# A decoder block on one core: first weights in places of their own, and another order of the first stage

## Chip, core and metric
One core of a Trainium2 chip runs the kernel. The metric is the time of one execution in device microseconds; lower is better. TensorE multiplies matrices into PSUM (eight banks of 128 x 512 float32), VectorE, ScalarE and GpSimd work on tiles of 128 partitions, and SyncE issues the DMAs. Each engine runs its own list of instructions strictly in order and waits on semaphores for the others.

## What is computed
A decoder block on x of 8 batches x 128 tokens x 512, all float32. `_layernorm` has no gain or bias.

```python
attn = jnp.einsum('ds,td->st', w1, w2) * sparse_mask            # 512 x 512
y = jnp.einsum('bds,st->bdt', layernorm(x), attn) + b2
x = x + gelu(y)                                                 # first stage
q, k, v = layernorm(x) @ wq, ctx @ wk, ctx @ wv                 # 32 query, 8 key/value heads of 128
x = x + softmax(rope(q) @ rope(k).T / sqrt(128) + mask) @ v @ wo
x = x + (silu(lora_w1(n)) * lora_w3(n)) @ lora_w2               # n = layernorm(x), hidden 1376
```

## The kernel before
Every float32 product is made of three float32r products: each operand is a high part (a cast) and a low part (value minus high part), and the helper `three` (L256 to L260) issues high x high, high x low, low x high. So every tile that TensorE reads is made twice: ScalarE casts the high part, VectorE or GpSimd subtracts to get the low part.

**Stream of chunks.** Weights and context come as 96 chunks of 128 x 512 (256 KB). Chunks 0 to 7 are w1 and w2 in turn, 8 to 15 the transposed context, 16 to 26 the weights of the first pair of heads (k, four q, two v, four o), and so on. SyncE loads them into a ring of four places (`RING`); chunk c waits until the low part of chunk c - 4 is made. ScalarE makes the high parts, VectorE the low parts of chunks 0 to 7, and GpSimd those of the rest, one after the other.

**First stage.** TensorE multiplies w1 by w2 in four steps k (each wants chunks 2k and 2k+1) into four banks; VectorE multiplies by the sparse mask, and the result `at` is split into parts. For each batch b, x is normalised (norm 1), transposed by TensorE into bank 4 or 5, split into `xT_h` (ScalarE) and `xT_l` (VectorE), and mixed: 12 matmuls with `at` and one for the bias, into bank 6 or 7. ScalarE takes the GELU, GpSimd adds it to x (the residual), VectorE takes the statistics (`norm_stats`), GpSimd the power -1/2, VectorE normalises (norm 2), and TensorE transposes again. The transpositions of both norms go in one written order, `turns_a`, whose place decides the bank and the waits: transposition i waits for the low part of i - 2. A loop over b (0 to 10, on each engine) interleaves these: norm 2 of a batch runs `LAG` = 3 steps behind its mixing.

**First projections.** Seven tiles (`early_tiles`, 12 matmuls each, a K or a Q head for half of the tokens) are projected inside the last steps; each is rotated by three VectorE instructions (`rope`) and one GpSimd add (`add_rope`). Then come 64 slots (a head group of a batch each). Slot 0 starts with the scores, which want tiles 0 to 4. The tiles 0 to 4 are of the first half of the tokens, 5 to 9 of the second; a Q tile wants the transposed norm 2 of all four batches of its half.

**In the loop over b before**, ScalarE's list is: splits, chunks, GELU; GpSimd's: (first two steps a power for two x batches), residual b, power of norm 2, chunks, adds; VectorE's: normalisation of norm 2, a rotation, splits, normalisation of norm 1, statistics.

Of the kernel before, what the change touches and what calls it, by code (L numbers as in the profile page):

```python
# [87 lines left out]
def decoder_block(nc, stream, x, mask, consts, spmask, b2, w1q, w3q, w2q, a_cols, bg_rows, bu_rows,  # L88
                  a2_cols, b2_rows, out):
    with ExitStack() as ctx:  # L90
# [15 lines left out]
        nmean = sb(ctx, "nmean", [P, B])  # L106
        shift = sb(ctx, "shift", [P, B])
# [23 lines left out]
        stg = sb(r2, "stg", [P, RING, 512])  # L131
        cT_h = sb(r2, "cT_h", [P, KC, TOK], F32R)
# [92 lines left out]
        in_stg = [sem(f"in_stg{r}") for r in range(RING)]  # L225
        chunk_hi, chunk_lo, wlo = sem("chunk_hi"), sem("chunk_lo"), sem("wlo")
        agg, vepd, powd, xnd = sem("agg"), sem("vepd"), sem("powd"), sem("xnd")
# [42 lines left out]
        def chunk_dst(c):  # L270

            if c < CH_A:
                hi, lo = (w2_h, w2_l) if c % 2 else (w1_h, w1_l)
                return hi[:, c // 2], lo[:, c // 2]
            if c < CH0:
# [11 lines left out]
        def chunk_src(c):  # L287

            src = stg[:, c % RING, :]
            if c >= CH0 and place_of(c)[1][0] == "v":  # L290
                return src.rearrange("p (k c) -> p k c", k=KC)
            return src
# [15 lines left out]
        turns_a = [(1, 0), (1, 1)]  # L308
        for b in range(B + LAG):
            turns_a += [(1, b + 2)] * (b + 2 < B) + [(2, b - LAG)] * (b >= LAG)  # L310
# [3 lines left out]
        early_tiles = {B - 1: [0], B: [1, 2], B + 1: [3, 4], B + 2: [5, 6]}  # L314
        PRE = 4

        def early_chunks(b):

            rest, steps = CH0 + CH_EVEN - CH_A - PRE, B + LAG - 1
            return range(CH_A + PRE + rest * min(b, steps) // steps,  # L320
                         CH_A + PRE + rest * min(b + 1, steps) // steps)
# [40 lines left out]
        def _(sp):  # L362
            def load_chunk(c, turn=None, src=None):
                if c >= RING:

                    if c - RING < CH_A:
                        sp.wait_ge(wlo, c - RING + 1)
                    else:
                        sp.wait_ge(chunk_lo, at(c - RING - CH_A + 1, RING, turn))
                sp.dma_start(stg[:, c % RING, :], stream[c] if src is None else src)\  # L370
                  .then_inc(in_stg[c % RING], 16)

            for c in range(RING):
                load_chunk(c)
            sp.dma_start(cst[:], consts).then_inc(in_cst, 16)
            for b in range(2):
                sp.dma_start(xres[:, b, :], x[b]).then_inc(in_x[b], 16)
            for c in range(RING, CH_A):
                load_chunk(c)
            sp.dma_start(b2_raw[:], b2).then_inc(in_b2, 16)  # L380
            for b in range(2, 4):
                sp.dma_start(xres[:, b, :], x[b]).then_inc(in_x[b], 16)
            sp.dma_start(spm[:], spmask.rearrange("(m p) t -> p m t", p=P)).then_inc(in_spm, 16)
            for b in range(4, B):
                sp.dma_start(xres[:, b, :], x[b]).then_inc(in_x[b], 16)
            sp.dma_start(maskq[:], mask.rearrange("b q k -> q b k")).then_inc(in_mask, 16)
            for c in range(CH_A, 4 * RING):
                load_chunk(c)
            with sp.Fori(0, (NCH - 4 * RING) // RING) as turn:
                for r in range(RING):  # L390
                    place = sp.snap(turn * RING + (4 * RING + r))
                    load_chunk(4 * RING + r, turn, stream[bass.ds(place, 1)].rearrange("a p n -> (a p) n"))
# [26 lines left out]
        def _(pe):  # L419
# [5 lines left out]
            for k in range(KC):  # L425
# [9 lines left out]
            def transpose_a(norm, b):  # L435
                i = place_a[norm, b]
                pe.wait_ge(xnd, i + 1)
# [7 lines left out]
            def project(t, turn):  # L445

                half, e = t // TE, t % TE
                g = half // 2

                pe.wait_ge(chunk_lo, at(first_chunk(g) + e - CH_A + 1, CPT, turn))  # L450
# [13 lines left out]

            pe.wait_ge(in_cst, 16)
            transpose_a(1, 0)
            transpose_a(1, 1)


            for b in range(B + LAG):  # L470
                if 0 < b and b + 2 < B:
                    transpose_a(1, b + 2)
                if b >= LAG:
                    transpose_a(2, b - LAG)
                if b < B:
                    pe.wait_ge(tr_lo, place_a[1, b] + 1)
                    if b >= 2:
                        pe.wait_ge(gel, b - 1)
                    cols = slice(b * S, (b + 1) * S)
                    for k in range(KC):  # L480
                        if b == 0:
                            pe.wait_ge(at_lod, k + 1)
                        three(pe, ps[:, 6 + b % 2, :], xT_h[:, k, cols], xT_l[:, k, cols],
                              at_h[:, k, :], at_l[:, k, :], k == 0, False)
                    if b == 0:
                        pe.wait_ge(b2_lo, 1)
                        pe.wait_ge(b2_rest, 1)
                    pe.matmul(ps[:, 6 + b % 2, :], ones[:], b2_s[:], start=False, stop=True)\
                      .then_inc(ymm, 1)
                if b == 0:  # L490
                    transpose_a(1, 2)
# [4 lines left out]
            def transpose_c(b):  # L496
                pe.wait_ge(xnd, len(turns_a) + b + 1)
# [171 lines left out]
        def _(act):  # L669
            def chunk(c, turn=None):  # L670

                act.wait_ge(in_stg[c % RING], at(16 * (c // RING + 1), 16 * CPT // RING, turn))
# [30 lines left out]
            for m in range(KC):  # L703
# [8 lines left out]

            split_a(1, 0)
            split_a(1, 1)
            for c in range(CH_A, CH_A + PRE):
                chunk(c)
            for b in range(B + LAG):
                if b + 2 < B:
                    split_a(1, b + 2)
                if b >= LAG:  # L720
                    split_a(2, b - LAG)
                for c in early_chunks(b):
                    chunk(c)
                if b < B:
                    act.wait_ge(ymm, b + 1)
                    if b >= 2:
                        act.wait_ge(x1d, b - 1)
                    act.activation(yb[:, b % 2, :], ps[:, 6 + b % 2, :], ACT.Gelu).then_inc(gel, 1)
# [8 lines left out]
            def norm_c(b):  # L737
                act.wait_ge(powd, B // 2 + B + 1 + b)
                act.activation(shift[:, b:b + 1], nmean[:, b:b + 1], ACT.Copy, scale=rstd[:, 2, b:b + 1])\
                   .then_inc(shifted, 1)  # L740
                act.wait_ge(shifted, b + 1)
# [4 lines left out]
                act.activation(xn3[:, b % 2, :], xres[:, b, :], ACT.Identity, bias=shift[:, b:b + 1],  # L746
                               scale=rstd[:, 2, b:b + 1]).then_inc(xnd, 1)
# [150 lines left out]
        def _(dve):  # L898
            def norm_stats(norm, b):

                i = norm * B + b
# [6 lines left out]
                if norm == 2:  # L908
                    dve.tensor_scalar(nmean[:, b:b + 1], mv[:, norm, b, 0:1], -1.0, None, ALU.mult)
# [3 lines left out]
            def apply_norm(dst, norm, b):  # L913
                return dve.tensor_scalar(dst, xres[:, b, :], mv[:, norm, b, 0:1],
# [487 lines left out]
```

## Time and profile before

| | us |
|---|---|
| median of 3 runs (lowest, highest) | 725.23 (725.17, 725.58) |
| the profiled execution | 726.06 |
| its span on the core | 723.94 |
| TensorE busy in the span | 703.9 (97%) |
| VectorE, ScalarE, GpSimd busy | 489.6, 308.6, 353.4 |

The span is from the first to the last instruction of one profiled execution. Matmuls overlap in the engine and their ends are modelled, so a full TensorE shows as busy without being at its peak. "Granted clock" is TensorE's: 1.00 is 2.4 GHz, 0.50 is 1.2 GHz. The busy share of an engine says little about a stage in which engines wait for each other in turn; there the timeline and what ended each wait are to be read.

### The profile page before, as it was taken

The page shows a single profiled execution, that of the slowest core. Times are in us where ns is not written, and L with a number is a line of the kernel's source. Part 1 is how long each engine was busy: PE and PEld are TensorE (multiplying, and loading weights), DVE is VectorE, ACT ScalarE, POOL GpSimd, SP SyncE. Part 2 cuts the span into 40 slices and gives each one's busy share as a digit, 9 for nine tenths or more (in the row PEclk, how much of TensorE's full clock was granted, in tenths as well). Part 3 has the DMA queues.
Part 4 walks back from the last instruction along what each step waited for, and adds up shares of the span by engine and source line. Part 5 has one row for each costly group of instructions (what it writes and reads, how often), then busy time and mean ns, then how long its engine had stood idle before and what let it go on. Part 6 is the DMA issues. An engine that isn't in the chain of part 4 may idle for free. (4 is left out here: it accounts for less than half of the span.)

```text
span 723.9 us, 11822 instructions
## 1 busy us (share of the span) xinstructions
PE 703.9 (97%) x3634; PEld 585.3 (81%) x3634; DVE 489.6 (68%) x1293; ACT 308.6 (43%) x917; POOL 353.4 (49%) x300
## 2 busy tenths in 40 slices
PE   8799999999999999999999999999999999899997
PEld 6677888888888888888888888888888887676674
DVE  5877766666666566667656666676666567779865
ACT  5553234343534342434343434343444336875431
POOL 1698634353546243536452425464444243577633
PEclk9899999999999999999999999999999999999999
DMA  8533111111111100101120011121100006000011
GB/s 294 183 87 88 43 32 30 31 43 30 45 45 43 30 29 29 43 29 44 43 58 16 29 29 43 29 57 47 43 18 27 1 1 199 1 1 1 0 59 58
DMA packets 19630, 35.50 MB, mean 49 GB/s; under 512 B 2635, under 2 KB 3659, under 8 KB 19587
## 3 DMA queue, kind: packets, MB, share of 16 engines
q1 hardware_dynamic: 19587, 35.01, 15.9%
q8 instruction: 17, 0.28, 0.2%
q14 instruction: 26, 0.21, 0.1%
HBM read 32.91 MB, written 2.10 MB: 48 GB/s over the span
## 5 line engine op out<-in xcount | busy, mean ns | idle before, releaser
L1247 POOL TENSOR_TENSOR pr<-pr,rc 128x512 f32<-128x512 f32 x64 | 66.6, 1041 | 293.8 <-DVE rc L1072 293.8
L754 ACT CAST pT_h<-ps 128x512 fp32r<-128x512 f32 x64 | 37.5, 585 | 240.9 <-PE ps L526 240.9
L1024 DVE TENSOR_TENSOR pT_l<-ps,pT_h 128x512 fp32r<-128x512 f32 x64 | 44.3, 692 | 104.6 <-ACT pT_h L754 104.5
L258 PE MATMUL ps<-wo_h,o_h 128*128 128x512 f32 x256 | 106.5, 416 | 1.2 <-DVE o_l L1036 1.0
L1218 POOL TENSOR_TENSOR qr<-qr,rot 128x512 f32<-128x512 f32 x80 | 102.6, 1290 | 9.9 <-DVE rot L978 9.9
L258 PE MATMUL ps<-xT_h,wq_h 128*128 128x512 f32 x256 | 104.1, 407 | 0.8 <-DVE rot L978 0.7
L794 ACT ACTIVATE pr<-pr,nmx 128x128 f32<-128x128 f32 x256 | 99.7, 393 | 11.9 <-DVE nmx L1053 11.9
L260 PE MATMUL ps<-xT_h,wq_l 128*128 128x512 f32 x256 | 100.3, 392 | 0.0
L260 PE MATMUL ps<-wo_h,o_l 128*128 128x512 f32 x256 | 100.2, 391 | 0.0
L259 PE MATMUL ps<-wo_l,o_h 128*128 128x512 f32 x256 | 100.2, 391 | 0.0
L259 PE MATMUL ps<-xT_l,wq_h 128*128 128x512 f32 x256 | 99.7, 390 | 0.0
L515 PEld LDWEIGHTS ps<-qr 128*128 128x128 f32 x512 | 66.9, 191 | 5.2
L515 PE MATMUL ps<-qr 128*128 128x128 f32 x512 | 67.4, 274 | 0.0
L975 DVE TENSOR_TENSOR qr<-ps,cst 128x512 f32<-128x512 f32 x80 | 55.3, 691 | 14.1 <-PE ps L260 13.1
L1053 DVE CUSTOM_DVE_ANT_0 pr<-ps,maskq 128x128 f32<-128x128 f32 x256 | 58.5, 284 | 3.2 <-issue 3.2
L258 PEld LDWEIGHTS ps<-wo_h,o_h 128*128 128x128 f32 x256 | 48.2, 188 | 11.2 <-DVE o_l L1036 2.6
L260 PEld LDWEIGHTS ps<-wo_h,o_l 128*128 128x128 f32 x256 | 48.1, 188 | 11.0
L260 PEld LDWEIGHTS ps<-xT_h,wq_l 128*128 128x128 f32 x256 | 48.0, 188 | 10.4
L258 PEld LDWEIGHTS ps<-xT_h,wq_h 128*128 128x128 f32 x256 | 48.3, 189 | 10.0 <-issue 1.8
L977 DVE TENSOR_TENSOR rot<-ps,cst 64x512 f32<-64x512 f32 x80 | 55.4, 693 | 1.1
L978 DVE TENSOR_TENSOR rot<-ps,cst 64x512 f32<-64x512 f32 x80 | 54.7, 684 | 1.1
L259 PEld LDWEIGHTS ps<-wo_l,o_h 128*128 128x128 f32 x256 | 48.4, 189 | 8.3 <-issue 0.2
(156 smaller groups left out, 1516.2 us busy)
## 6 DMA issues: line engine op xcount, KB each, us to landing
stg<-in_stream SPq DMA_DIRECT2D x96, 256.0 KB, 2.6
xres<-in_x SPq DMA_DIRECT2D x8, 256.0 KB, 6.9
out<-ost SPq DMA_DIRECT2D x8, 256.0 KB, 2.1
spm<-in_spmask SPq DMA_DIRECT2D x1, 1024.0 KB, 7.8
g_raw<-in_w1q SPq DMA_DIRECT2D x1, 688.0 KB, 4.6
g_raw<-in_w3q SPq DMA_DIRECT2D x1, 688.0 KB, 6.3
bg_raw<-in_bg_rows SPq DMA_DIRECT2D x1, 516.0 KB, 7.8
bu_raw<-in_bu_rows SPq DMA_DIRECT2D x1, 516.0 KB, 9.2
```

Source lines behind the costliest of these rows:

```text
L258: pe.matmul(dst, a_hi, b_hi, start=first, stop=False)
L259: pe.matmul(dst, a_hi, b_lo, start=False, stop=False)
L260: return pe.matmul(dst, a_lo, b_hi, start=False, stop=last)
L515: mm = pe.matmul(scores[:, n % 2, h, :], qr[:, n // 4 % 2, 1 + h, cols], qr[:, n // 4 % 2, 0, cols], start=True, stop=True)
L794: last = act.activation(pr[:, n % 2, h, :], pr[:, n % 2, h, :], ACT.Exp, bias=nmx[:, n % 2, h:h + 1], scale=-1.0, accum_out=rs[:, n % 2, h ...
L975: dve.tensor_tensor(qr[:, half % 2, e, :].rearrange("p (b s) -> p b s", b=4), src, table(0, DK, cosT), ALU.mult)
L977: dve.tensor_tensor(dst[0:h], src[h:DK], table(h, DK, sinT), ALU.mult)
L978: dve.tensor_tensor(dst[h:DK], src[0:h], table(0, h, sinT), ALU.mult).then_inc(rope_mul, 1)
L1024: dve.tensor_tensor(pT_l[:], ps[:, 4, :], f(pT_h[:]), ALU.subtract).then_inc(pT_lod, 1)
L1053: last = dve.tensor_tensor_reduce(pr[:, n % 2, h, :], scores[:, n % 2, h, :], maskq[:, b, :], -1.0, HIGHEST, ALU.add, ALU.min, nmx[:, n % ...
L1218: pool.tensor_tensor(qr[:, half % 2, e, :], qr[:, half % 2, e, :], rot[:, t % 2, :], ALU.add)\
L1247: pool.tensor_tensor(pr[:, n % 2], pr[:, n % 2], rc[:, n % 2, :].rearrange("p (h a) -> p h a", a=1) .to_broadcast([P, HG, P]), ALU.mult).t ...
```

## The change
- **Own places for the first weights**: chunks 4 to 7 go into `first_w`, which lies over `cT_h`. They no longer wait for the ring. ScalarE's cast of chunk 8, the first that writes `cT_h`, waits for all low parts of the weights. DMAs are reordered: all weights, constants, x0, x1, the bias, x2, the sparse mask, then the rest.
- **Order of chunks**: the context's halves are streamed even ones first, then the five weights of tiles 0 to 4, then the odd halves (`stream_of`); `chunks_by` spreads them over the steps.
- **TensorE**: the transpositions of batches 0 and 1 stand ahead of the last product of the weights; batches 0 and 1 are mixed together, k by k; in each step the mixing comes ahead of the transpositions; the mixing uses the banks 6, 7, 0, 1 in turn.
- **Norm 1 of batches 2 to 7** is made by ScalarE (a shift and an activation) instead of VectorE, with a negated mean from VectorE. Powers of norm 1 are made one by one instead of in pairs.
- **Lists of VectorE, ScalarE and GpSimd** in the loop are in a new order.

```diff
+        r3 = ExitStack()
+        first_w = sb(r3, "first_w", [P, CH_A - RING, 512])
+        r3.close()
         cT_h = sb(r2, "cT_h", [P, KC, TOK], F32R)
...
-        early_tiles = {B - 1: [0], B: [1, 2], B + 1: [3, 4], B + 2: [5, 6]}
-        PRE = 4
+        early_tiles = {6: [0], 7: [1], 8: [2], 9: [3, 4], 10: [5, 6]}
+        chunks_by = {0: 0, 1: 1, 2: 2, 3: 3, 4: 4, 5: 6, 6: 9, 7: 11, 8: 12, 9: 15, 10: CH_CTX + CH_EVEN}
...
+            return range(CH_A + chunks_by[b - 1], CH_A + chunks_by[b])
+
+        early_order = ([CH_A + 2 * k for k in range(KC)] + [CH0 + e for e in range(TE)]
+                       + [CH_A + 2 * k + 1 for k in range(KC)])
...
+        y_bank = [6, 7, 0, 1]
...
SyncE
+                elif c >= CH_A:
+                    sp.wait_ge(wlo, c - CH_A + 1)
...
TensorE
+            for k in range(KC - 1):
+                weight_product(k)
             pe.wait_ge(in_cst, 16)
             transpose_a(1, 0)
             transpose_a(1, 1)
+            weight_product(KC - 1)
+            for k in range(KC):
+                pe.wait_ge(at_lod, k + 1)
+                for b in range(2):
+                    if k == 0:
+                        pe.wait_ge(tr_lo, place_a[1, b] + 1)
+                    mix(b, k)
+                if k == 1:
+                    transpose_a(1, 2)
+            transpose_a(1, 3)
...
+            for b in range(3, B + LAG):
+                if b < B:
+                    mix_all(b)
+                if b + 2 < B:
                     transpose_a(1, b + 2)
+                transpose_a(2, b - LAG)
                 for t in early_tiles.get(b, []):
                     project(t, None)
...
ScalarE
+                if c == CH_A:
+                    act.wait_ge(wlo, CH_A)
...
+            def norm_a(b):
+                i = place_a[1, b]
+                act.wait_ge(powd, powers(0, b))
+                act.wait_ge(tr, i - 1)
+                apply_norm(xn[:, i % 2, :], 0, b).then_inc(xn_act, 1)
...
+            for b in range(3, B + LAG + 1):
+                if b <= B:
+                    gelu(b - 1)
+                if b + 1 < B:
+                    split_a(1, b + 1)
+                if b - 1 >= LAG:
+                    split_a(2, b - 1 - LAG)
                 if b + 2 < B:
+                    norm_a(b + 2)
+                if b < B + LAG:
+                    for c in early_chunks(b):
+                        chunk(c)
...
VectorE
+            for b in range(2, B + LAG + 1):
+                if LAG <= b < B + LAG:
                     norm_a(2, b - LAG)
+                if b + 1 < B:
+                    split_a(1, b + 1)
+                if b - 1 >= LAG:
+                    split_a(2, b - 1 - LAG)
+                for t in early_tiles.get(b - 1, []):
                     rope(t, None)
+                if b + 3 < B:
+                    stats_x(b + 3)
+                if b - 2 < B:
+                    dve.wait_ge(x1d, b - 1)
+                    norm_stats(1, b - 2)
...
GpSimd
+            for b in range(2, B + LAG + 1):
+                if b + 3 < B:
+                    inverse(0, b + 3)
+                if b - 1 < B:
+                    residual(b - 1)
+                if b - 2 < B:
+                    inverse(1, b - 2)
+                for t in early_tiles.get(b - 1, []):
                     add_rope(t, None)
+                if b < B + LAG:
+                    for c in early_chunks(b):
+                        chunk(c)
```

In the text below "power (2,b)" is `inverse(1, b)`, the power for norm 2 of batch b, "power x(b)" is `inverse(0, b)`, and "(1,b)" or "(2,b)" is the transposition or split of a batch for norm 1 or 2.

## Rows read from the trace of the kernel before
**Rows 1.** Windows: length, busy (x) of PE, PEld, DVE, ACT, POOL, clock, DMA share, GB/s.
```profile
5.60:22.60 17.00, 12.42 (x57) 9.71 (x57) 13.74 (x29) 9.78 (x17) 2.22 (x2) 0.98 1.01 340
22.60:28.31 5.71, 5.71 (x13) 4.34 (x14) 4.95 (x11) 2.48 (x4) 4.23 (x4) 0.50 0.37 124
29.34:80.79 51.45, 47.58 (x227) 37.39 (x225) 40.09 (x74) 21.56 (x39) 43.07 (x39) 1.00 0.31 87
81.00:723.90 642.90, 632.87 (x3316) 528.71 (x3314) 429.46 (x1178) 271.97 (x854) 302.19 (x251) 1.00 0.12 36
```
**Rows 2.** Timeline, TensorE and ScalarE: start, us, line, out<-in, [idle before <-releaser].
```profile
22.60 0.79 PE L258 MATMUL ps<-at_h,xT_h 128*128 128x512 f32 x1 [2.92 <-DVE xT_l L929]
...
30.18 0.60 ACT L728 ACTIVATE yb<-ps 128x512 f32<-128x512 f32 x1
...
50.98 0.48 PE L258 MATMUL ps<-at_h,xT_h 128*128 128x512 f32 x1
...
53.80 0.39 PE L488 MATMUL ps<-b_s,ones 128*128 128x512 f32 x1
...
80.79 1.05 PE L515 MATMUL ps<-qr 128*128 128x128 f32 x8
```
**Rows 3.** Timeline, VectorE: the first statistics and the first use of the mask.
```profile
8.66 0.69 DVE L904 BATCH_NORM_STATS2 stats<-xres 128x6 f32<-128x512 f32 x1 [0.35 <-DMA xres<-in_x]
...
18.20 0.69 DVE L951 TENSOR_TENSOR atf<-ps,spm 128x512 f32<-128x512 f32 x1 [0.40 <-DMA spm<-in_spmask]
```
**Rows 4.** Windows of 1 us around TensorE's two stops (columns as in rows 1).
```profile
12.00:13.00 1.00, 0.00 (x0) 0.00 (x0) 0.96 (x4) 0.92 (x3) 0.51 (x1) 1.00 0.94 348
...
22.00:23.00 1.00, 0.40 (x1) 0.40 (x2) 1.00 (x2) 0.31 (x1) 0.00 (x0) 0.50 1.06 388
```
**Rows 5.** Groups by form, 0 to 81 us: busy, mean ns of one, idle before.
```profile
L904 DVE BATCH_NORM_STATS2 stats<-xres 128x6 f32<-128x512 f32 x16 | 11.0, 688 | 0.9 <-POOL xres L1231 0.5 <-DMA xres<-in_x 0.4
L929 DVE TENSOR_TENSOR xT_l<-ps,xT_h 128x512 fp32r<-128x512 f32 x16 | 11.0, 690 | 8.7 <-ACT xT_h L710 8.7
...
L1231 POOL TENSOR_TENSOR xres<-xres,yb 128x512 f32<-128x512 f32 x8 | 10.5, 1310 | 3.0 <-ACT yb L728 2.8
...
L975 DVE TENSOR_TENSOR qr<-ps,cst 128x512 f32<-128x512 f32 x7 | 4.8, 686 | 3.1 <-PE ps L260 3.1
...
L1204 POOL TENSOR_TENSOR wv_l<-stg,wv_h 128x512 fp32r<-128x512 f32 x2 | 2.6, 1284 | 0.0
```
**Rows 6.** Norm 3 in the tail: groups of ScalarE, and VectorE's negation from the timeline.
```profile
L746 ACT ACTIVATE xn<-xres,shift,rstd 128x512 f32<-128x512 f32 x8 | 6.5, 817 | 0.3
...
L739 ACT ACTIVATE shift<-nmean,rstd 128x1 f32<-128x1 f32 x8 | 2.4, 294 | 2.2 <-POOL rstd L1263 2.2
...
612.47 0.15 DVE L909 TENSOR_SCALAR nmean<-mv 128x1 f32<-128x1 f32 x1
```
**Rows 7.** Timeline: normalisations on VectorE, and GpSimd's instruction at the same time.
```profile
49.97 0.55 DVE L914 TENSOR_SCALAR xn<-xres,mv,rstd 128x512 f32<-128x512 f32 x1
...
52.66 0.55 POOL L1235 TENSOR_TENSOR rstd<-vep,cst 128x1 f32<-128x1 f32 x1
53.17 1.28 POOL L1204 TENSOR_TENSOR wq_l<-stg,wq_h 128x512 fp32r<-128x512 f32 x1
...
53.77 0.97 DVE L914 TENSOR_SCALAR xn<-xres,mv,rstd 128x512 f32<-128x512 f32 x1
...
70.93 1.62 DVE L914 TENSOR_SCALAR xn<-xres,mv,rstd 128x512 f32<-128x512 f32 x1
...
70.97 1.29 POOL L1218 TENSOR_TENSOR qr<-qr,rot 128x512 f32<-128x512 f32 x1 [2.09 <-DVE rot L978]
```
**Rows 8.** DMA issues (count, KB, median us to landing); one load and its use, timeline.
```profile
stg<-in_stream SPq DMA_DIRECT2D x96, 256.0 KB, 2.6
...
54.62 0.33 SPq L370 DMA_DIRECT2D stg<-in_stream  x1
...
58.01 0.62 ACT L685 CAST wo_h<-stg 128x512 fp32r<-128x512 f32 x1 [1.42 <-DMA stg<-in_stream]
```

More of the change, by code:

```diff
@@ L378, in _ @@
-            for c in range(RING, CH_A):
-                load_chunk(c)
[L380 to L385, printed above, removed]
+            load_x(0)
+            load_x(1)
+            sp.dma_start(b2_raw[:], b2).then_inc(in_b2, 16)
@@ L386, in _ @@
+            load_x(2)
+            sp.dma_start(spm[:], spmask.rearrange("(m p) t -> p m t", p=P)).then_inc(in_spm, 16)
+            for b in range(3, 6):
+                load_x(b)
+            for c in range(CH_A, CH_A + RING):
+                load_chunk(c)
+                if c < CH_A + 2:
+                    load_x(c - CH_A + 6)
             sp.dma_start(maskq[:], mask.rearrange("b q k -> q b k")).then_inc(in_mask, 16)
-            for c in range(CH_A, 4 * RING):
+            for c in range(CH_A + RING, 6 * RING):
@@ L423, in _, with weight_product @@
                 pe.matmul(ps[:, 7, 0:P], idle[:], idle[:], start=True, stop=True)
-            for k in range(KC):
+            def weight_product(k):
                 pe.wait_ge(chunk_hi, 2 * k + 2)
@@ L436, in transpose_a @@
                 i = place_a[norm, b]
-                pe.wait_ge(xnd, i + 1)
+                pe.wait_ge(*made_by(norm, b))
                 if i >= 2:
@@ L463, in project, with mix, mix_bias, mix_all @@
                 mm.then_inc(tile_mm, 1)
+            def mix(b, k):
+                cols = slice(b * S, (b + 1) * S)
+                three(pe, ps[:, y_bank[b % 4], :], xT_h[:, k, cols], xT_l[:, k, cols],
+                      at_h[:, k, :], at_l[:, k, :], k == 0, False)
+            def mix_bias(b):
+                pe.matmul(ps[:, y_bank[b % 4], :], ones[:], b2_s[:], start=False, stop=True).then_inc(ymm, 1)
+            def mix_all(b):
+                pe.wait_ge(tr_lo, place_a[1, b] + 1)
+                if b >= 4:
+                    pe.wait_ge(gel, b - 3)
+                for k in range(KC):
+                    mix(b, k)
+                mix_bias(b)
+            for k in range(KC - 1):
+                weight_product(k)
             pe.wait_ge(in_cst, 16)
@@ L467, in _ @@
             transpose_a(1, 1)
-            for b in range(B + LAG):
-                if 0 < b and b + 2 < B:
-                    transpose_a(1, b + 2)
[L473 to L491, printed above, removed]
+            weight_product(KC - 1)
+            for k in range(KC):
+                pe.wait_ge(at_lod, k + 1)
+                for b in range(2):
+                    if k == 0:
+                        pe.wait_ge(tr_lo, place_a[1, b] + 1)
+                    mix(b, k)
+                if k == 1:
+                    transpose_a(1, 2)
+            transpose_a(1, 3)
+            pe.wait_ge(b2_lo, 1)
+            pe.wait_ge(b2_rest, 1)
+            mix_bias(0)
+            mix_bias(1)
+            mix_all(2)
+            transpose_a(1, 4)
+            for b in range(3, B + LAG):
+                if b < B:
+                    mix_all(b)
+                if b + 2 < B:
+                    transpose_a(1, b + 2)
+                transpose_a(2, b - LAG)
                 for t in early_tiles.get(b, []):
@@ L702, in _, with split_at @@
                .then_inc(b2_rest, 1)
-            for m in range(KC):
+            def split_at(m):
                 act.wait_ge(attd, m + 1)
@@ L713, in _ @@
+            def norm_a(b):
[3 more added lines that the diff above has]
+                apply_norm(xn[:, i % 2, :], 0, b).then_inc(xn_act, 1)
             split_a(1, 0)
             split_a(1, 1)
-            for c in range(CH_A, CH_A + PRE):
-                chunk(c)
-            for b in range(B + LAG):
-                if b + 2 < B:
[L719 to L728, printed above, removed]
+            split_at(0)
@@ L899, in norm_stats @@
             def norm_stats(norm, b):
-                i = norm * B + b
+                i = place_s[norm, b]
                 if i >= 2:
```

231 lines of the change are left out of this document (124 added, 107 removed).

## The prediction
> **What bounds the kernel now.** I read the windows first. After 81 us TensorE is busy 632.87 of 642.90 us, so nothing can be won or lost there except by moving its start; the stretch before it holds gaps [rows 1]. The product of the two first weights and the first mixing (5.60 to 22.60) has TensorE busy 12.42 of 17.00 us, the first mixing takes 5.71 us because the granted clock is 0.50, and from 29.34 to 80.79 the engine is busy 47.58 of 51.45 us. Then the timeline: the attention loop begins with the scores of slot 0 at 80.79, the first GELU at 30.18, and the first mixing starts after 2.92 us of waiting [rows 2]. The time of the kernel moves by what the 80.79 moves by, since behind it TensorE has no room. The change also touches the tail (semaphore counts, where the small product of norm 3 stands), at a cost of nothing: the instructions and their order on each engine stay.
>
> **The start.** The change gives weights 4 to 7 their own room, so they no longer wait for the ring, and puts them ahead of the constants and x. The queue moved 340 GB/s in 5.60 to 22.60 [rows 1]. x0 now has 1.05 MB more ahead of it: 1.05/0.34 = 3.1 us, so its statistics start at 8.66 + 3.0 = 11.7 instead of 8.66 [rows 3]. Two statistics (2 x 1.08), the power (0.55, bare) and the first normalisation (0.55) end near 15.0; two transpositions of 0.41 follow, and the fourth product of the weights starts at 15.9, an idle TensorE of about 1 us before it. Its first column is out near 16.8. The sparse mask has 0.26 MB less ahead of it, so it lands at about 17.3 against 18.2 [rows 3]. From there VectorE's list is: mask, mask, low half 0, split (1,1), mask, low half 1, mask, low half 2, statistics of x3, low half 3, nine steps of 0.61 and one of 1.15: low half 0 is done at 19.4, low half 3 at 24.2. TensorE mixes batches 0 and 1 together, k by k (6 matmuls, 1.4 us, per k), 19.4 to 25.8, transposes (1,3), adds the biases, and the first GELU starts at 27.1, against 30.18. 2.7 us of that is the clock: with waits of 1 us and less I expect the granted clock to stay at 1.00. A stop of that kind at 12 to 13 us left it there; it fell near 22, when TensorE had stood since 22.60 - 2.92 = 19.68 [rows 2, 4]. So 3.1 us are won up to here.
>
> **The loop over steps.** TensorE's own work for a step is a mixing (50.98 to its 13th matmul at 53.80, so 3.0 us) and two transpositions (0.8), together 3.8 us [rows 2]. What other engines do decides. Units [rows 5]: VectorE split 0.61 from start to start, statistics 1.08 with their two small instructions; a rotation's three 0.69 instructions 2.13; GpSimd residual add 1.26 from start to start, low half of a chunk 1.27, power 0.55 [rows 7]; ScalarE cast 0.6 [rows 8]. The six normalisations that move cost ScalarE 0.29 + 0.82 = 1.15 us each [rows 6], hidden: ScalarE is busy 21.56 of 51.45 us [rows 1]. They add a negation to each statistics on VectorE, 0.15 us of which half lies beside the next instruction [rows 6]: 1.15 in all.
> The change also queues the head of each step differently. GpSimd now does: power of x(b+3), residual b-1, power (2,b-2), chunks. VectorE does: normalisation (2,b-3), splits, statistics of x(b+3), statistics (2,b-2). So GpSimd's residual stands behind a power that waits for statistics, which stand behind a normalisation that waits for GpSimd's last power. Nothing of TensorE is in this ring. It costs 2.3 (power, residual, power) + normalisation + 2 splits 1.22 + statistics 1.15 + 0.15 of signals.
> The price of the normalisation is the open cost. Bare it takes 0.55 us (49.97) [rows 7]. Whenever it meets a GpSimd tensor operation it ends 0.29 us after that one: 53.77 + 0.97 = 54.74 against 53.17 + 1.28, and 70.93 + 1.62 = 72.55 against 70.97 + 1.29 [rows 7]. In the new order it is released by a power whose successor on GpSimd is always ready (a chunk in steps 2 to 6, a rotation's add or chunk later), so it starts together with it, as at 70.93. I take 1.54 for it, with 0.55 as the other end. The ring is then 6.3 us, against TensorE's 3.8.
> By the Trainium skill (SBUF — State Buffer, Who interferes with whom) whichever of the two starts first holds the shared pair of ports for its whole instruction; taken by the displayed starts, the normalisation at 70.93 came first and would have been done in 0.55, where the row has 1.62. So the page's rule, if VectorE came first, gives the second rival below, and the row speaks against it.
>
> The walk, each time the end of a GpSimd power unless named. Residual 0 follows the GELU, 27.7 to 29.0. Power x5 starts 29.0; x6 starts 34.65 (only one split in that step); x7 starts 40.9. Power (2,2) ends 43.2. Step 5 has no x, but statistics (2,3) stand behind two splits: power (2,3) ends 47.6. Then GpSimd is full: two chunks and a residual, power (2,4) 52.0; three chunks, residual, power (2,5) 57.9; rotation add, two chunks, residual, power (2,6) 63.8. Behind it VectorE: normalisation 1.46, split 0.61, rotation 2.13, statistics 1.08, so power (2,7) ends 69.75. GpSimd goes on with a rotation add and chunks 20, 21, 22: 74.8.
> Here a second queue bites. Chunk 26 goes into the ring place of chunk 22, so its load starts at 75.0 and lands after 2.6 us, the median; one that ScalarE waited for took 3.4 (issued 54.62, used 58.01) [rows 8]: 77.6 to 78.4. ScalarE's list has the chunks of step 10 ahead of its split of (2,7). It therefore casts chunk 26 to 78.2 and ends the split at 78.8, VectorE ends the low part at 79.6, and project 6, which needs it, runs 79.7 to 82.45 (12 matmuls of 0.23). Slot 0 begins at about 82.5. TensorE waits meanwhile, 62.8 to 65.3, 71.6 to 74.0 and 76.8 to 79.7; the one extra PSUM pair for the mixing hides nothing there.
> Sum: 3.1 us won up to the first GELU, 4.8 lost from there (55.4 us instead of 50.6), so 82.5 against 80.79, +1.7. The profiled execution took 726.06 us with a span of 723.94; the median of the runs is 725.23, 0.8 below it. I apply the difference to the median: **727.0 us**. What the start costs either way (x0, the mask, 1 us each) and the landing (0.8) give 725.3 to 728.5 for this case.
>
> **Rivals.**
> 1. *The clock falls (slower).* TensorE stands 2.9 us ahead of project 6. In the trace it stood for 2.92 us up to 22.60, and the granted clock fell to 0.50 at the end of that and stayed there for 13 matmuls, 5.71 us instead of 3.0 [rows 1, 2, 4]. Ahead of project 6 this falls on work with no slack behind it: +2.7 to 3, so 730.0. It decides once the wait is as long as that one; waits of 2.4 us earlier are hidden by the ring. By the Trainium skill (TensorE: Matmul & The Clock Gate, What's actually happening) the slow clock is the state of an idle array, which would make 730 the likelier end of the two; the trace has one such fall only.
> 2. *The normalisations aren't held up.* Four of them are on the chain ((2,0), (2,1), (2,2), (2,6)), 1.0 us each: 82.5 - 4.2 = 78.3, so 722.8. For it: signals may come late enough for GpSimd to be between instructions, as in half of the present ones. Against it: 70.93.
> 3. *The stage does what the change says.* TensorE alone after 26.8: six mixings 18.0, twelve transpositions 4.9, seven projections 19.3, some 0.7 of gaps: slot 0 at 69.7, 714.1. For it: every engine has room on average (GpSimd 43.07 of 51.45) [rows 1]. Against it: the ring and ScalarE's queue, which averages don't show.
>
> **How the numbers follow.** Forecast 0.45, rival 1 0.23, rival 2 0.22, rival 3 0.10. The measurement tells 0.2%, 1.45 us, from no change. Faster (below 723.8): all of rival 3, most of rival 2 (0.19), 0.03 of the forecast, 0.32. Slower (above 726.7): rival 1 and 0.26 of the forecast, 0.49. Within: 0.19. The range 720.5 to 730.8 leaves out rival 3 and the ends of rival 1. Forecast and rivals lie on both sides; the likeliest one's own range is 725.3 to 728.5.
>
> **What would show it.** First GELU near 27; no 0.50 clock before 30; every VectorE normalisation of the second norm at 1.3 to 1.6 us; GpSimd idle ahead of the powers of x6 and x7; ScalarE idle ahead of chunk 26 on a DMA, with the cast of (2,7) right behind it; slot 0 at 82.5. Wrong if normalisations take 0.55, if that cast comes before chunk 26 lands, or if the scores start before 80.

## The result and the profile after

The changed kernel takes **728.73 us** (median of 6, 727.87 to 731.37), the kernel before beside it 725.2 (6, 724.35 to 726.37). The ratio is 1.0059, interval 1.0047 to 1.0071: slower by 0.6%. The forecast was 727.0 us. The profiled execution of the changed kernel took 731.37 us (span 729.6), so it is the slowest of the six, 2.6 above the median.

**The start.** The windows of the changed kernel, columns as in [rows 1]:

```profile
5.60:22.60 17.00, 15.73 (x71) 12.22 (x72) 14.20 (x29) 11.30 (x19) 1.26 (x2) 1.00 1.05 364
...
26.62:80.33 53.71, 43.87 (x198) 34.86 (x197) 41.06 (x73) 26.03 (x48) 43.64 (x42) 0.93 0.27 74
80.33:85.59 5.26, 5.26 (x13) 4.15 (x14) 1.87 (x3) 0.68 (x2) 3.36 (x3) 0.50 0.67 191
85.59:729.60 644.01, 633.36 (x3317) 529.10 (x3315) 429.60 (x1178) 272.16 (x854) 302.03 (x250) 1.00 0.12 36
```

TensorE is busy 15.73 of the first 17 us instead of 12.42, and the last row is again full. The lines of the timeline that answer to [rows 2, 3]: first statistics, first use of the mask, first mixing, first GELU.

```profile
11.19 0.69 DVE L1008 BATCH_NORM_STATS2 stats<-xres 128x6 f32<-128x512 f32 x1 [0.32 <-DMA xres<-in_x]
...
16.88 1.28 DVE L1037 TENSOR_TENSOR atf<-ps,spm 128x512 f32<-128x512 f32 x2
...
19.00 0.50 PE L263 MATMUL ps<-at_h,xT_h 128*128 128x512 f32 x1 [0.18 <-DVE at_l L1042]
...
26.62 1.09 ACT L791 ACTIVATE yb<-ps 128x512 f32<-128x512 f32 x2
```

The first GELU comes 3.56 us sooner than in the trace of the kernel before. How much of that is the new order, and how much the clock, is told under e11_places_only.

**The loop.** GpSimd's timeline, then VectorE's, each to be read with what was waited for:

```profile
28.60 0.55 POOL L1318 TENSOR_TENSOR rstd<-vep,cst 128x1 f32<-128x1 f32 x1
...
34.20 0.55 POOL L1318 TENSOR_TENSOR rstd<-vep,cst 128x1 f32<-128x1 f32 x1 [2.03 <-DVE vep L1014]
...
40.38 0.55 POOL L1318 TENSOR_TENSOR rstd<-vep,cst 128x1 f32<-128x1 f32 x1 [2.62 <-DVE vep L1014]
...
42.66 1.26 POOL L1310 TENSOR_TENSOR cT_l<-stg,cT_h 128x512 fp32r<-128x512 f32 x1
```

```profile
42.73 1.48 DVE L1023 TENSOR_SCALAR xn<-xres,mv,rstd 128x512 f32<-128x512 f32 x1 [1.42 <-POOL rstd L1318]
...
69.92 1.50 DVE L1023 TENSOR_SCALAR xn<-xres,mv,rstd 128x512 f32<-128x512 f32 x1 [0.67 <-POOL rstd L1318]
```

These are the powers of x5, x6 and x7, 5.6 and 6.2 us apart, with GpSimd idle ahead of two of them. All eight normalisations of norm 2 look like the two shown, 1.48 to 1.51 us. The one at 42.73 runs beside GpSimd's chunk from 42.66 and ends (44.21) 0.29 us behind it.

**The end of the stage.** ScalarE from 70 us, then VectorE's last split, then TensorE:

```profile
75.41 0.62 ACT L758 CAST wo_h<-stg 128x512 fp32r<-128x512 f32 x1 [5.46 <-DMA stg<-in_stream]
76.88 0.62 ACT L758 CAST wo_h<-stg 128x512 fp32r<-128x512 f32 x1 [0.84 <-DMA stg<-in_stream]
78.40 0.62 ACT L758 CAST wo_h<-stg 128x512 fp32r<-128x512 f32 x1 [0.91 <-DMA stg<-in_stream]
78.93 0.58 ACT L784 CAST xT_h<-ps 128x512 fp32r<-128x512 f32 x1
...
79.54 0.69 DVE L1030 TENSOR_TENSOR xT_l<-ps,xT_h 128x512 fp32r<-128x512 f32 x1 [3.39 <-ACT xT_h L784]
```

```profile
38.79 1.23 PE L489 MATMUL ps<-cst,xn 128*128 128x128 f32 x8 [1.96 <-DVE xT_l L1030]
44.96 1.68 PE L489 MATMUL ps<-cst,xn 128*128 128x128 f32 x8 [1.97 <-DVE xT_l L1030]
65.58 0.71 PE L489 MATMUL ps<-cst,xn 128*128 128x128 f32 x4 [2.28 <-DVE xn L1023]
...
80.33 0.77 PE L263 MATMUL ps<-xT_h,wq_h 128*128 128x512 f32 x1 [3.20 <-POOL wo_l L1310]
85.59 1.50 PE L583 MATMUL ps<-qr 128*128 128x128 f32 x8
```

ScalarE waits 5.46 us for the load of chunk 24 and then for 25 and 26, with the transposed batch 7 ready in PSUM. Project 6 starts right behind VectorE's low part, which ends at 80.23 (79.54 + 0.69); the releaser named in its row, a low part of `wo` on GpSimd, isn't what it waits for: the low parts of its own weights, `wq`, were all made by 55.45. Slot 0 starts at **85.59**, against 80.79. Windows of 2 us around TensorE's waits:

```profile
46.00:48.00 2.00, 2.00 (x7) 1.71 (x7) 1.27 (x4) 1.53 (x4) 1.51 (x2) 0.50 0.00 0
...
66.00:68.00 2.00, 2.00 (x8) 1.63 (x6) 1.97 (x4) 0.59 (x1) 0.67 (x1) 0.51 0.20 25
...
82.00:84.00 2.00, 2.00 (x6) 1.54 (x6) 0.23 (x1) 0.00 (x0) 1.69 (x2) 0.50 0.74 175
```

The granted clock fell to its lower level (1.2 GHz) three times, with the waits of 1.97, 2.28 and 3.20 us (behind them, or near the end of the last); the wait of 1.96 us at 38.79 was followed by none. Project 6 took 5.26 us of it (second window row above) where 12 matmuls of 0.23 are 2.75.

### The profile page after: what moved, and what is told of

Read it like the earlier page. It is cut to its first block and busy times, and to the rows that moved or that the text cites. A ratio compares the mean times of both kernels' runs of the same rounds, so it can differ in the third digit from the quotient of the medians.

```text
span 729.6 us, 11808 instructions
## 1 busy us (share of the span) xinstructions
PE 706.2 (97%) x3634; PEld 587.5 (81%) x3634; DVE 491.4 (67%) x1293; ACT 315.4 (43%) x929; POOL 353.4 (48%) x303
## 5 line engine op out<-in xcount | busy, mean ns | idle before, releaser
L263 PE MATMUL ps<-xT_h,wq_h 128*128 128x512 f32 x256 | 105.9, 414 | 3.2 <-POOL wo_l L1310 3.2
L264 PE MATMUL ps<-xT_l,wq_h 128*128 128x512 f32 x256 | 101.3, 396 | 0.0
L264 PEld LDWEIGHTS ps<-xT_l,wq_h 128*128 128x128 f32 x256 | 49.3, 193 | 8.7
L1093 DVE TENSOR_TENSOR rot<-ps,cst 64x512 f32<-64x512 f32 x80 | 55.4, 693 | 1.1
```

The source lines that it names most:

```text
L263: pe.matmul(dst, a_hi, b_hi, start=first, stop=False)
L264: pe.matmul(dst, a_hi, b_lo, start=False, stop=False)
L1093: dve.tensor_tensor(dst[0:h], src[h:DK], table(h, DK, sinT), ALU.mult)
```

## The experiments

Nothing is left out of any of these kernels. "Slot 0" is the start of its scores in the profiled execution, and the span from there on is 643 to 644 us in all. The first GELU of kernels with the same start lay between 26.2 and 27.8 us from one profiled execution to the next, so slot 0 is also given from the GELU. Gains between two kernels are differences of medians. The six executions of the changed kernel spread over 3.5 us, and the kernel before had medians from 724.75 to 725.32 beside the others, so a gain over the changed kernel is sure to 1 or 1.5 us only: by the ratios e1 gains 4.2 us instead of 3.4, e4 3.1 instead of 2.3, and e9 against e8 1.2 instead of 2.0.

| kernel | us (lowest, highest) | ratio to before (interval) | slot 0 | less first GELU |
|---|---|---|---|---|
| before | 725.2 (724.35, 726.37) | 1 | 80.79 | 50.6 |
| changed | 728.73 (727.87, 731.37) | 1.0059 (1.0047, 1.0071) | 85.59 | 59.0 |
| e1_split_first | 725.36 (724.26, 726.76) | 1.0001 (0.9992, 1.001) | 81.60 | 54.0 |
| e2_fill | 728.59 (726.61, 730.59) | 1.0049 (1.0031, 1.0068) | 82.46 | 55.6 |
| e3_yield | 728.57 (728.32, 729.99) | 1.0046 (1.0033, 1.0059) | 84.80 | 57.0 |
| e4_residual_first | 726.47 (725.13, 730.02) | 1.0016 (1.0007, 1.0026) | 84.24 | 56.5 |
| e5_both | 723.71 (722.44, 724.73) | 0.9977 (0.9969, 0.9986) | 78.73 | 52.4 |
| e6_vector_norm | 732.44 (730.87, 733.54) | 1.0101 (1.0088, 1.0114) | 85.71 | 58.5 |
| e7_three | 721.54 (721.01, 722.15) | 0.9948 (0.9935, 0.9961) | 76.84 | 49.5 |
| e8_order | 721.10 (719.29, 722.63) | 0.9941 (0.9927, 0.9955) | 76.55 | 49.4 |
| e9_order_yield | 719.14 (718.48, 721.12) | 0.9924 (0.9912, 0.9937) | 73.96 | 47.2 |
| e10_shift | 725.59 (723.8, 727.19) | 1.001 (1.0, 1.0019) | 79.29 | 53.1 |
| e11_places_only | 724.31 (723.96, 724.94) | 0.9993 (0.9984, 1.0002) | 78.95 | 51.4 |
| e12_split_yield | 722.80 (722.29, 723.4) | 0.9969 (0.9957, 0.9981) | 77.09 | 49.4 |

**e1_split_first: ScalarE's last split ahead of its last chunks.**

```diff
-                if b - 1 >= LAG:
+                if b - 1 >= LAG and b < B + LAG:
                     split_a(2, b - 1 - LAG)
+                if b == B + LAG - 1:
+                    split_a(2, B - 1)
```

> ScalarE's split of (2,7) stands ahead of the four chunks of step 10 instead of behind them. Theory A (what ends the stage is ScalarE's list: the split waits for chunk 26, whose load waits for chunk 22): ScalarE makes the split right after the transposition, near 74; project 6 starts behind VectorE's second rotation of that step, near 77, instead of 80.3; TensorE stands 0.3 us there instead of 3.2, so the clock stays at 1.00 and project 6 takes 2.75 us; slot 0 starts near 79.8; the time falls by 2.8 us where the clock did not fall and by 5 to 6 where it did, to about 724.5 to 725.5 in the median. Theory B (the rings of VectorE and GpSimd alone set the end, and another wait takes the place of this one): slot 0 moves by less than 0.5 us and the time stays at 728 to 729.

Measured 725.36 us, 3.4 less than the changed kernel: the time of theory A. ScalarE's timeline of this kernel:

```profile
72.47 0.58 ACT L784 CAST xT_h<-ps 128x512 fp32r<-128x512 f32 x1 [5.33 <-PE ps L489]
72.95 0.62 ACT L758 CAST wo_h<-stg 128x512 fp32r<-128x512 f32 x1
75.63 0.62 ACT L758 CAST wo_h<-stg 128x512 fp32r<-128x512 f32 x1 [2.05 <-DMA stg<-in_stream]
```

The split runs 6.5 us earlier, and TensorE's wait ahead of project 6 is gone. Against theory A the clock did fall, behind a wait ahead of project 5, and slot 0 began at 81.60 instead of 79.8, with a first GELU 1.0 us later than in the changed kernel's profile:

```profile
74.44 0.77 PE L263 MATMUL ps<-cT_h,wk_h 128*128 128x512 f32 x1 [2.01 <-DVE rot L1096]
...
81.60 1.05 PE L583 MATMUL ps<-qr 128*128 128x128 f32 x8
```

That wait isn't the edit's doing: e2 below has it too, 2.01 us at 73.70, with the split where it was. In the changed kernel's profile TensorE had been at the lower clock from 66 to 69 us, came later to project 5 and stood 0.42 us. Behind the first GELU project 6 starts 2.5 us sooner than in that profile (51.25 against 53.71) and takes 2.75 us instead of 5.26, so the 3.4 us of the median may hold both, less waiting and in some executions the clock.

So one instruction behind four casts in a list is as much as the whole measured loss, though not the whole fault, as the rest shows.

**e2_fill: six small products of TensorE in the wait ahead of project 6.**

```diff
+                    if t == 6:
+                        for _ in range(6):
+                            pe.matmul(ps[:, 7, 0:P], idle[:], idle[:], start=True, stop=True)
                     project(t, None)
```

> Six products of the zero tile with itself (128 x 128, about 3 us together) into the free bank 7, between project 5 and project 6, where TensorE stood 3.2 us. Nothing of the block's computation is changed. Theory A (the granted clock fell because TensorE stood there, and that fall costs 2.6 us or more on a path without slack, in some executions): the clock stays at 1.00 from 77 to 86, project 6 takes 2.75 us instead of 5.3, slot 0 starts near 82.9, and the median is 727.5 to 728.0, with a smaller spread than 727.9 to 731.4. Rival: the clock falls for something earlier (the waits at 43 and 63) or its fall is hidden; then the median and the spread stay.

Measured 728.59 us, from 726.61 to 730.59: neither the lower median nor the smaller spread that theory A wanted. In its profiled execution (727.48 us) project 6 did run at the full clock and slot 0 began at 82.46, where the prediction had it (82.5; 82.9 in the text above). But the clock was at 0.52 in 42 to 44 us and at 0.66 and 0.50 in 74 to 78, behind waits of 1.96 and 2.01 us. How the executions of 730.5 differ isn't seen; all six have a mean clock of 0.993 or 0.994. Project 5, itself at the lower clock, ended at 78.12 here, so the products filled 1.5 us and not 3.2. The test is inconclusive on the price of the clock in the median.

**e3_yield: GpSimd stands until the normalisation that it released is done.**

```diff
                     inverse(1, b - 2)
+                    pool.wait_ge(xn_dve, b + 1)
```

> After each power for norm 2 GpSimd waits until VectorE has made that normalisation, so the two never meet. Theory A (a normalisation of 0.55 us is held up to 1.5 us by the GpSimd instruction beside it): every one of norm 2 takes 0.55 us; the powers of x6 and x7 start 1.0 and 2.0 us earlier (33.2, 38.4 instead of 34.20, 40.38); GpSimd gives about 0.6 us per step back while it is the full engine (steps 5 to 8), so slot 0 is some 2 us earlier in all and the median 726.5, with 725.5 to 727.5 allowed. Rival (the normalisation is slow for another reason, such as the wait for its semaphore): they stay at 1.5 us and the kernel is slower by up to 8 x 1.5 us.

Measured 728.57 us. The group of the eight normalisations, 28 to 76 us, here and, in the second row, in the changed kernel (busy, mean ns, idle before):

```profile
L1023 DVE TENSOR_SCALAR xn<-xres,mv,rstd 128x512 f32<-128x512 f32 x8 | 4.4, 546 | 10.4 <-POOL rstd L1318 10.4
```

```profile
L1023 DVE TENSOR_SCALAR xn<-xres,mv,rstd 128x512 f32<-128x512 f32 x8 | 12.0, 1497 | 7.5 <-POOL rstd L1318 7.5
```

GpSimd's next instruction is all of the 0.95 us, eight times. The expected 2.2 us didn't come in the median: 0.16, with a scatter of more than 1 us on either side. Project 6 waits 3.97 us instead of 3.20, and stands at the lower clock in the profiled execution:

```profile
79.54 0.77 PE L263 MATMUL ps<-xT_h,wq_h 128*128 128x512 f32 x1 [3.97 <-POOL wo_l L1310]
```

**e4_residual_first: the residual ahead of the power of x(b+3).**

```diff
+                if b - 1 < B:
+                    residual(b - 1)
                 if b + 3 < B:
                     inverse(0, b + 3)
-                if b - 1 < B:
-                    residual(b - 1)
```

> In GpSimd's steps the residual stands ahead of the power of x(b+3) instead of behind it. Theory A (the ring: the residual, ready long before, waits behind a power that waits for VectorE): the residual runs in the hole ahead of the powers of x6 and x7; power (2,1) is about 0.8 us earlier and power (2,2) about 1.5 (from 36.0 and 42.1), TensorE's two waits of 2 us at 37 and 43 shrink by as much, and slot 0 and the median are about 1.5 us earlier: 727.2. Rival (VectorE's own list is the limit there): the residual moves, nothing else does, the time stays.

Measured 726.47 us, 2.3 less than the changed kernel, against 1.5 expected. From the first GELU the second normalisation starts after 9.1 us (36.88 - 27.77) instead of 9.9, and the last after 41.0 instead of 43.3, or 42.6 in e1 and e2, whose lists are the changed kernel's up to there and whose clock fell at 40 us instead of 45. The residual behind a power that waits for VectorE was a real part of the ring.

**e5_both: e1 and e4 together.**

> Both edits at once: ScalarE's split of (2,7) ahead of the chunks of step 10, and GpSimd's residual ahead of the power of x(b+3). Theory A (two separate waits in a row: the ring early, ScalarE's list late): the gains of 3.4 and 2.3 us add up, 728.7 - 5.7 = 723.0, 722.5 to 724, which is below the kernel before. Theory B (both take the same slack away): 725 to 726, as the first edit alone.

Measured 723.71 us. The sum of the two gains is 5.6, and 5.0 came; they lie on one path, one behind the other. This version is faster than the kernel before.

**e6_vector_norm: norm 1 of batches 2 to 7 on VectorE again, all else as changed.**

```diff
-                if b + 2 < B:
-                    norm_a(b + 2)
...
+                if b + 2 < B:
+                    norm_x(b + 2)
```

> One part of the change undone inside its new order: norm 1 of batches 2 to 7 is applied by VectorE again (no negated mean, no shift). Theory A (the ring runs through VectorE, so each of them lies in it): 0.5 us more per step for x6, x7 and (2,3), and up to 1 us more ahead of the first GELU, since two of them stand between VectorE's mask and split instructions; slot 0 and the median 2 to 2.5 us later, 730.5 to 731.5. Rival (ScalarE's part in the change does nothing, VectorE has the room): within 0.5 us of 728.7.

Measured 732.44 us, 3.7 more than the changed kernel (3.0 by the ratios), against 2 to 2.5 expected. TensorE waits for these normalisations, and they lengthen the ring:

```profile
35.80 1.09 PE L489 MATMUL ps<-cst,xn 128*128 128x128 f32 x8 [2.24 <-DVE xn L1049]
42.39 1.09 PE L489 MATMUL ps<-cst,xn 128*128 128x128 f32 x8 [2.52 <-DVE xn L1049]
...
82.87 0.47 PE L263 MATMUL ps<-xT_h,wq_h 128*128 128x512 f32 x1 [2.92 <-POOL wo_l L1316]
```

So that part of the change is a gain in this order of lists. The last row also shows a wait of 2.92 us with no lower clock behind it.

**e7_three, e10_shift, e12_split_yield: the added wait, with the split first.** e7_three also lets ScalarE cast two chunks (16 and 18 of the stream) a step later than GpSimd's list has them:

```diff
+        casts_by = {0: 0, 1: 1, 2: 2, 3: 3, 4: 4, 5: 6, 6: 8, 7: 10, 8: 12, 9: 15, 10: CH_CTX + CH_EVEN}
...
ScalarE
-                    for c in early_chunks(b):
+                    for c in early_casts(b):
```

> GpSimd waits for each normalisation of norm 2, as in the run before that gained nothing (728.57), but ScalarE makes the split of (2,7) ahead of the last chunks, and casts chunks 16 and 18 one step later, behind the GELU. Theory A (the 0.95 us per normalisation was won up to step 5 and lost again because ScalarE stood 4.8 us for chunk 16 with the GELU of batch 6 behind it): that GELU follows its mixing at once, and the time is 1 to 2 us below the 725.4 of the kernel with only the early split: 723.5 to 724.5. Rival (GpSimd, full from step 5 on, gives all of it back by its own waits of 0.66 us): 725 to 726.5.

> The kernel e1_split_first (725.36 us) with the casts of two chunks on ScalarE one step later, and GpSimd without the added wait of e7_three (721.54 us). Nothing is left out. It parts the two edits that e7_three made together. Theory A: both are needed, since without the added wait ScalarE stands less for the chunk in question but the ring of VectorE and GpSimd is as long as before: 723.5 to 725.0 us, and all eight normalisations at 1.5 us. Theory B: ScalarE's wait for a chunk was all of it, 721.5 to 722.5 us. Theory C: the added wait was all of it, 725.0 to 725.5 us.

> The changed kernel with ScalarE's split of batch 7 ahead of its last chunks (e1_split_first, 725.36 us) and GpSimd's wait for each normalisation of norm 2 (e3_yield, 728.57 us where the split stood behind), no shifted casts. Nothing is left out. Theory A: the wait's gain is real, and in e3_yield the list of ScalarE took it back, since the last split there stood behind a chunk that GpSimd frees. With the split ahead the last normalisation, which in e3_yield starts 41.1 us behind the first GELU against 42.6 in e1_split_first, tells, and the split behind it is 0.95 us shorter: 725.4 - 1.5 - 0.9 = 723.0, between 722.3 and 723.7 us. Theory B: the shifted casts were needed for it, the GELU of batch 6 behind the chunk wait takes all of it: 724.7 to 725.5 us.

Measured 721.54, 725.59 and 722.80 us. e7 gave 2 us more than its text wanted. e10 has the shift without the wait: no gain, theory C of its text within 0.1, and its normalisations take 1.5 us. e12 has the wait without the shift: 2.6 less than e1, theory A. The shift on top of the wait is worth 1.3 more. So e3's result hid a gain: with the split standing first, the same wait that brought 0.16 us brings 2.6.

**e8_order, e9_order_yield: statistics (2,b-2) and their power ahead of those of x(b+3), in steps 2 to 5.** Both have e1's and the shifted casts; e9 has the wait of e3 too, in the steps without an x.

```diff
VectorE
+                if b - 2 < B and b < 6:
+                    dve.wait_ge(x1d, b - 1)
+                    norm_stats(1, b - 2)
                 if b - 1 >= LAG:
                     split_a(2, b - 1 - LAG)
...
GpSimd
-                if b + 3 < B:
-                    inverse(0, b + 3)
                 if b - 1 < B:
                     residual(b - 1)
                 if b - 2 < B:
                     inverse(1, b - 2)
+                if b + 3 < B:
+                    inverse(0, b + 3)
```

> The ring is taken apart: in steps 2 to 5 VectorE takes the statistics (2,b-2) ahead of those of x(b+3), GpSimd makes the residual and power (2,b-2) ahead of the power of x(b+3); with it the early split of (2,7) and chunks 16 and 18 a step later on ScalarE. Theory A (the ring, not the work of an engine, is what costs up to step 5): a step there costs 4.1 to 4.6 us instead of 6.2, TensorE's waits of 2 us at 37 and 43 are gone, from step 5 on GpSimd's own work sets the pace, and slot 0 starts near 78, 3.5 us earlier than with the early split alone where the clock holds: 721.5 to 723. Rival (a full VectorE or GpSimd sets it anyway): 724.5 to 725.5.

> The kernel e8_order (721.1 us) and in it a wait of GpSimd for the normalisation of norm 2 in the steps 5 to 9, where five of them still took 1.5 us instead of 0.55. Nothing is left out. Theory A: in these steps GpSimd is full (the normalisations stood 5.9 us apart in e8_order: a residual, a power and three chunks), so what VectorE wins GpSimd loses by standing 0.55 us and the signals in each step; only the last, ahead of the split of batch 7, is a gain of about 1 us at most. 720.0 to 721.5 us. Theory B: the price of every held up normalisation is on the path: 5 times 0.95 us, and 716.5 to 718 us.

Measured 721.10 and 719.14 us. Against e10 the order alone is worth 4.5 us. In e8 three of the eight normalisations take 0.55 and five 1.5. In e9 the wait frees those five and brings 2.0 us more (1.2 by the ratios, whose intervals overlap), between its two theories: less than five times 0.95, and whether more than the last one's alone isn't sure. GpSimd's timeline and the group of VectorE, 30 to 74 us, of e9:

```profile
36.56 1.28 POOL L1335 TENSOR_TENSOR xres<-xres,yb 128x512 f32<-128x512 f32 x1
37.80 0.55 POOL L1329 TENSOR_TENSOR rstd<-vep,cst 128x1 f32<-128x1 f32 x1
38.76 0.78 POOL L1329 TENSOR_TENSOR rstd<-vep,cst 128x1 f32<-128x1 f32 x1 [0.42 <-DVE vep L1022]
39.50 1.29 POOL L1321 TENSOR_TENSOR cT_l<-stg,cT_h 128x512 fp32r<-128x512 f32 x1
```

```profile
L1031 DVE TENSOR_SCALAR xn<-xres,mv,rstd 128x512 f32<-128x512 f32 x8 | 4.4, 545 | 8.7 <-POOL rstd L1329 8.7
```

The power of norm 2 now follows the residual at once, and the steps are 3.7 to 4.0 us apart (normalisations at 30.89, 34.86, 38.59, 42.57): TensorE's own 3.8. That is the ring gone up to there; the later four stand 4.9 to 6.2 us apart. e9_order_yield is the fastest version here, 0.8% under the kernel before.

**e11_places_only: the kernel before with chunks 4 to 7 in their own places, nothing else.**

```diff
-            for c in range(RING, CH_A):
-                load_chunk(c)
+            for c in range(RING, CH_A):
+                sp.dma_start(chunk_src(c), stream[c]).then_inc(in_w[c - RING], 16)
```

> The kernel before with one part of the change alone: chunks 4 to 7 in places of their own, in the old order of DMAs, of all lists and of the mixing. Nothing is left out. Theory A: the queue was full between 5.6 and 22.6 us also with the ring's waits, so the places alone bring the weights at most 1 us earlier, and the first mixing still meets the slow clock: 724.3 to 725.5 us, same as before. Theory B: the places are what wins the 3 us at the start: 722.0 to 723.0 us.

Measured 724.31 us, interval 0.9984 to 1.0002: no change that can be told, the time of theory A. The first mixing still starts at 22.09 behind a wait of 2.58 us, but in that execution at the full clock:

```profile
22.09 0.50 PE L262 MATMUL ps<-at_h,xT_h 128*128 128x512 f32 x1 [2.58 <-DVE xT_l L938]
```

and the first GELU came at 27.59. So the places alone leave the first mixing where it was; what moves it to 19.00 is the rest of the new start (loads, transpositions, mixing in another order). Of the 3.56 us counted against [rows 2], 2.6 are thus there without any new order: 0.5 up to the first mixing, 2.1 between it and the GELU, where the two executions differ by the clock alone. The kernel before has executions of both kinds, with mean clocks from 0.993 to 0.999, so the first GELU of one of its executions overstates what the new start wins. Against 27.59 the changed kernel's 26.62 is 1.0 us, and eleven profiled executions with the new start lie between 26.2 and 27.8; none of these had the lower clock before 30 us. At slot 0 the two executions of the old order are 1.8 us apart (80.79 and 78.95).

## Why the prediction was right and where it failed

**Direction and place: right.** The first GELU came at 26.62 against 27.1 forecast (x0's statistics 11.19 against 11.7, the mask 16.88 against 17.3), TensorE stayed at the full clock up to it, and the loop gave it back. Of the 3.1 us won at the start the prediction put 2.7 down to the clock; but it took them from one execution of the kernel before, and e11 shows the old order at the full clock too. The two queues named were the two causes: the split ahead of the last chunks brought 3.4 us (e1), the residual taken out of the ring 2.3 (e4), both together 5.0 (e5), and the ring taken apart 4.5 (e8 against e10).

**The ring: right.** Power x5 started at 28.60 (29.0), x6 at 34.20 (34.65), x7 at 40.38 (40.9); power (2,5) ended at 57.84 (57.9), (2,6) at 64.01 (63.8), (2,7) at 69.88 (69.75), chunk 22 at 75.05 (74.8). From the first GELU to slot 0 the walk gave 55.4 us; e2, with the same lists and project 6 at the full clock, has 55.6. Averages of busy time showed none of it; walking the in-order lists did. The walk said nothing of TensorE in steps 3 and 4, and it stood there too, 1.96 and 1.97 us.

**The held up normalisation: right in kind and size** (1.54 taken, 1.50 measured, 0.55 when GpSimd is made to stand). By the Trainium skill (SBUF — State Buffer, Who interferes with whom) the one that issues first gets the shared pair of ports for its whole instruction, and the other is blocked. The prediction took [rows 7] at 70.93, VectorE displayed 0.04 us ahead, to speak against that. In the changed kernel GpSimd is displayed 0.07 us ahead (42.66 and 42.73) and VectorE's instruction is the long one, which fits the page; and in e9 VectorE starts at 38.59, GpSimd's power at 38.76, and it is the power that is long, 0.78 instead of 0.55. A lead of 0.04 us in the display was probably too little to argue from.

**Rival 2's price: mis-sized.** Four normalisations at 1.0 us on the chain were to give 4.2 (four times 1.0 is 4.0). e3 gave 0.16, e12 against e1 2.6, e9 against e8 2.0. The sum took all four as lying on the last path. With ScalarE's split behind chunk 26 the gain was lost there (e3 against e12). That GpSimd, where it is full, also pays by standing part of what VectorE wins is argued: the gain of e12 is 2.6 us and not eight times 0.95.

**The last term: too small.** Project 6 was to start at 79.7 and started at 80.33: chunk 26 was cast from 78.40 to 79.02, not to 78.2, since each of the loads of 24, 25 and 26 waits for a GpSimd chunk and is then 2.8 to 3.4 us on its way (GpSimd's chunk 22 ended at 75.05). The prediction had taken 2.6 us, the median of all 96 loads, for the last of them, and 3.4 only for its range. That is 0.6 us; from the first GELU, which came 0.5 us sooner than forecast, it is 1.1, and the fall of the clock at 45 us can be part of it, since e1 and e2, where it fell at 40 instead, start the last normalisation 0.7 us sooner behind the GELU. Then slot 0 began at 85.59, not 82.5: the rest, 2.5 us, is the lower clock in project 6, rival 1 with its price of 2.7 to 3. The profiled execution is thus rival 1 (730.0 forecast, 731.37 measured).

**The step that failed is the choice between forecast and rival 1 as two cases.** They look like two kinds of execution of one kernel. Mean granted clocks of the six runs: 0.990 in those of 731.37 and 730.98 us, 0.993 to 0.996 in those of 727.87 to 729.00. The median, 728.73, lies between the two figures, 1.7 above the forecast and 0.2 over its own range. Project 6 is seen in the profiled execution alone. The mean clock alone doesn't part the executions: 728.04 us came with 0.996 and 727.87 with 0.993, and the six of e2 run from 726.6 to 730.6 us at 0.993 or 0.994. So how much of the 1.7 us is the clock isn't shown. The condition for a fall was wrong too: "once the wait is as long as that one", 2.92 us, with waits of 2.4 hidden. Waits of 1.97, 2.28 and 2.01 us (changed kernel, e1) had a fall behind them, one of 2.92 (e6) and one of 2.58 (e11) had none; nor had two of 2.52 in e6. A wait of 2.45 us at the same transposition had a fall in e4 and none in e1. By the Trainium skill (TensorE: Matmul & The Clock Gate, What's actually happening) the slow clock belongs to an idle array; the rows agree in that every fall stood behind a wait, and show that not every wait brings one. What decides among waits of this length stays open: e2 was to settle the price and didn't.

**Open too:** why e3's gain in its profiled execution (slot 0 2.0 us sooner behind the GELU) is not in its median. Its longer wait of 3.97 us may bring the lower clock in more executions (0.992 or 0.993 in four of five runs, 0.996 in one), which is argued, not shown. Part of the 2.0 us is the choice of execution: the changed kernel's profile is 2.6 us above its median, e3's 1.4 above its own, and e1 and e2 start the last normalisation 0.7 us sooner behind the GELU than that profile does.

## What to carry to other kernels

Before reordering a stage in which all engines have room on average, write down each engine's list as a ring (who waits for whom, in what order) and sum one turn; the turn's length, not busy time, sets the pace, and here one swap of two statistics and two powers took it from about 6 to 4 us. In each in-order list put what the bound engine waits for ahead of what waits for a load that another engine must free: one split behind four casts cost 3.4 us. Test a cause again after the first one is gone: the same added wait was worth 0.16 us, within the scatter, with the second fault in place and 2.6 without it.

## What the runs showed of the hardware

- A VectorE normalisation released by a GpSimd power, with another tensor instruction next in GpSimd's list, took 1.5 us in eight cases of eight; made to wait, GpSimd let it take 0.55 (mean 546 ns). The small power took 0.78 instead of 0.55 where VectorE had started 0.17 us ahead of it.
- TensorE's granted clock fell to 0.50 behind waits of 2.0 to 4.0 us, for 3 to 7 us, at places that differ between kernels with the same lists up to there: at 40 us behind waits of 1.98 (e1) and 1.96 (e2), not behind 1.96 (changed kernel) and 1.98 (e10) at the same instruction.
- The first GELU of one and the same start scatters by 1.6 us between profiled executions (26.2 to 27.8), so slot 0 of two profiles can't be compared to better than that.
